# Cross attention of sixteen heads: the next exponential moved ahead of the last copy of turned probabilities, the third copy moved to VectorE

**Profile.** One profiled execution on the slowest core, in us unless ns is written; L12 is line 12 of the kernel. 1 busy time (PEld: TensorE's weight loads), 2 busy tenths in 40 slices (PEclk: granted clock), 3 DMA queues, 4 the chain that ended last, 5 costly groups with the idle time before them and its releaser, 6 DMA issues. The chain is left out here.

```text
span 8968.7 us, 183945 instructions
## 1 busy us (share of the span) xinstructions
PE 7625.4 (85%) x51030; PEld 4648.4 (52%) x51380; DVE 6324.4 (71%) x14691; ACT 4826.7 (54%) x17929; POOL 2573.4 (29%) x3429
## 2 busy tenths in 40 slices
PE   2299888889899998998599938998999788888896
PEld 1165544446566665554366525665454444444464
DVE  7877688886444344998777655765674788888787
ACT  0066366665333333666477616774222677777663
POOL 3356222223100000222422242223000333333466
PEclk5589999996899999999799978999999999999996
DMA  0000000000000000000000000000000000000000
GB/s 24 2 3 6 4 0 0 0 0 5 24 1 1 1 1 6 0 0 1 6 0 0 3 6 4 0 0 14 1 0 10 9 0 0 0 0 0 3 3 21
DMA packets 48307, 35.41 MB, mean 4 GB/s; under 512 B 26518, under 2 KB 42926, under 8 KB 47481
## 3 DMA queue, kind: packets, MB, share of 16 engines
q1 hardware_dynamic: 48121, 32.96, 1.3%
HBM read 28.74 MB, written 4.19 MB: 4 GB/s over the span
## 5 line engine op out<-in xcount | busy, mean ns | idle before, releaser
L1290 PEld LDWEIGHTS l_moe_y<-l_moe_wd,l_moe_hg 128*128 128x128 f32 x5888 | 735.7, 193 | 338.2 <-DVE l_moe_hg L1470 208.1
L1290 PE MATMUL l_moe_y<-l_moe_wd,l_moe_hg 128*128 128x128 f32 x5888 | 821.2, 283 | 32.6 <-DVE l_moe_hg L1470 23.8
L2687 ACT ACTIVATE l_attn_prob<-l_attn_score,l_attn_negmax 128x128 f32<-128x128 f32 x2048 | 731.0, 383 | 150.4 <-DVE l_attn_negmax L2814 150.3
L1263 PE MATMUL l_moe_u<-l_moe_xT,l_moe_wu 128*128 128x512 f32 x1472 | 766.9, 603 | 12.4 <-issue 12.4
L1347 ACT ACTIVATE l_moe_h<-l_moe_u,l_moe_ub 128x512 f32<-128x512 f32 x576 | 394.2, 687 | 687.8 <-PE l_moe_u L1263 687.5
L1470 DVE TENSOR_TENSOR l_moe_hg<-l_moe_h,l_moe_g 128x512 f32<-128x512 f32 x512 | 351.9, 687 | 580.9 <-ACT l_moe_h L1347 578.2
L499 ACT ACTIVATE l2x_a_prob<-l2x_a_score,l2x_a_negmax 128x128 f32<-128x128 f32 (+1 forms) x2048 | 680.8, 352 | 80.8 <-DVE l2x_a_negmax L617 80.7
L2567 PE MATMUL l_attn_score<-l_attn_kd,l_attn_qk 128*128 128x512 f32 x1024 | 526.0, 595 | 0.0
L1217 POOL TENSOR_TENSOR l_moe_rstd<-l_moe_rstd,keep_minus_half 128x4 f32<-128x4 f32 x32 | 34.3, 1073 | 1664.0 <-DVE l_moe_rstd L1495 1664.0
L2687 ACT ACTIVATION_READ_ACCUMULATOR l_attn_prob<-l_attn_score,l_attn_negmax 128x1 f32 x2048 | 453.6, 221 | 0.0
L354 PE MATMUL l_attn_turned<-keep_ident,l_attn_prob 128*128 128x128 f32 x2048 | 335.9, 287 | 132.4 <-ACT l_attn_prob L499 130.0
(11 more groups left out here) (476 smaller groups left out, 20241.9 us busy)
## 6 DMA issues: line engine op xcount, KB each, us to landing
out<-keep_x SPq DMA_DIRECT2D x1, 4096.0 KB, 15.9
l_xattn_kin<-in_ctxT SPq DMA_DIRECT2D x128, 19.2 KB, 2.0
l_moe_wu<-in_l_moe_wu SPq DMA_DIRECT2D x1, 2304.0 KB
l_moe_wd<-in_l_moe_wd SPq DMA_DIRECT2D x1, 2304.0 KB
l_xattn_cin<-in_ctxT SPq DMA_DIRECT2D x64, 19.2 KB, 1.9
l2x_ctx_c<-in_ctx SPq DMA_DIRECT2D x1, 1232.0 KB
l_compress_wck<-in_l_attn_wck SPq DMA_DIRECT2D x1, 1024.0 KB, 5.1
l_compress_wcv<-in_l_attn_wcv SPq DMA_DIRECT2D x1, 1024.0 KB, 7.2
```

The source lines that it names most:

```text
L1263: pe.matmul(u_b[(p * J + j) % 2][:], wu[:, j, :], xT[p][:], start=True, stop=True).then_inc(sem["up_ready"], 1)
L1290: mm = pe.matmul(y_b[:, s, :], hg[(p * J + j) % 2][:, s * S:(s + 1) * S], wd[:, j, :], start=(j == 0 and s == 0 and not gate_bias), stop=( ...
L2687: i = act.activation(prob[b][:, j, :], score[b][:, j, :], ACT.Exp, bias=negmax[b][:, j:j + 1], accum_out=sums[p][:, b, 4 * j + c:4 * j + c ...
```

**Starting point.**

- time, median of three runs: 8950.94 us
- the profiled execution's own time: 8970.48 us
- its span: 8968.7 us
- PE busy / DVE busy / ACT busy / POOL busy, whole span: 85% / 71% / 54% / 29%
- 8500 to 8750 us (layer 3's cross attention): PE / DVE / ACT / POOL busy: 244.18 / 204.02 / 171.93 / 169.99 us of 250.00
- granted TensorE clock there: 1.00 of full speed
- ScalarE's copy of a turned group (L971), whole kernel: x512, 290.7 us, 591 ns each

**Task.**

```python
qh = (q @ Wq + bq).reshape(B, LQ, HEADS, D_K).transpose(0, 2, 1, 3)
kh = (k @ Wk + bk).reshape(B, LKV, HEADS, D_K).transpose(0, 2, 1, 3)
vh = (v @ Wv + bv).reshape(B, LKV, HEADS, D_K).transpose(0, 2, 1, 3)
scores = jnp.einsum('bhqd,bhkd->bhqk', qh, kh) * scale
attn = jax.nn.softmax(scores, axis=-1)
out = jnp.einsum('bhqk,bhkd->bhqd', attn, vh)
concat = out.transpose(0, 2, 1, 3).reshape(B, LQ, D_MODEL)
return concat @ Wo + bo
...
x = _layernorm(x + _L0_xattn_ref(x, ctx_512, ctx_512, ...), axis=-1)
...
x = _layernorm(x + _L3_xattn_ref(x, ctx_512, ...), axis=-1)
```

**Modification.** The next sequence's exponential is issued on ScalarE ahead of the copy of the last turned group (group 3) instead of behind it. The copy of the third group (group 2) is issued by VectorE, between its shift and its residual, with a semaphore of its own, `pT_third`; the waits of TensorE are renumbered to it. In the diff the loops around the copies are unchanged.

```diff
-                   "probs_turned pT_copied pv_done ..."
+                   "probs_turned pT_copied pT_third pv_done ..."
...
             def turn_probs(n, p, c):
                 if c == 0:
                     pe.wait_ge(sem["probs_ready"], n + 1)
-                reach(pe, sem["pT_copied"], n * 4 + c - 1)
+
+                if c == 0:
+                    reach(pe, sem["pT_third"], n)
+                else:
+                    reach(pe, sem["pT_copied"], n * 3 + c - 1)
...
             def weigh(n, p, c):
-                pe.wait_ge(sem["pT_copied"], n * 4 + c + 1)
+                if c == 2:
+                    pe.wait_ge(sem["pT_third"], n + 1)
+                else:
+                    pe.wait_ge(sem["pT_copied"], n * 3 + (c + 1 if c < 2 else 3))
...
         @block.scalar
...
                 if within(n, 1, count):
                     copy_v(n + 1, 1 - p)
-                copy_pT(n, p, 2)
-                copy_pT(n, p, 3)
                 if within(n, 1, count):
                     exps(n + 1, 1 - p)
+                copy_pT(n, p, 3)
...
         @block.vector
...
+            def copy_pT(n, p, c):
+                dve.wait_ge(sem["probs_turned"], n * 4 + c + 1)
+                reach(dve, sem["pv_done"], n * 4 + c - 1)
+                dve.tensor_copy(pT[c % 2][:], turned[c % 2][0:keys]).then_inc(sem["pT_third"], 1)
...
                 if nxt:
                     maxima(n + 1, 1 - p)
                     shift(n + 1, 1 - p)
+                copy_pT(n, p, 2)
                 if last:
                     residual(n - 1, 1 - p, nxt)
                 inverse(n, p)
```

More of the change, by code:

```diff
@@ L757, in row_attention @@
                    "qk_copied v_copied kd_ready scores_ready max_ready shifted probs_ready halved quartered "
-                   "probs_turned pT_copied pv_done inv_step inv_ready inv_turned invT_copied oT_ready "
+                   "probs_turned pT_copied pT_third pv_done inv_step inv_ready inv_turned invT_copied oT_ready "
                    "xb_ready r_ready stats_ready mv_ready var_ready rstd_ready normed")
```

**Outcome.** Run time went up by 4.2%.

| | before | after |
|---|---|---|
| time, median | 8949.29 us (4 runs, 8945.4 to 8951.36) | 9324.11 us (4 runs, 9321.82 to 9331.96) |
| span of the profiled execution | 8968.7 us | 9320.0 us |
| mean time from one maximum to the next, layer 0 / layer 3 | 6.55 / 6.27 us | 8.91 / 9.14 us |
| granted TensorE clock, layer 0's cross attention (440 to 862 us / 440 to 1010 us) | 0.92 | 0.77 |
| granted TensorE clock, layer 3's cross attention (8421 to 8817 us / 8570 to 9160 us) | 0.98 | 0.71 |

The kernel is slower: ratio 1.0421, 95% interval 1.0403 to 1.0439, 375 us. The mean times are the stretch from the first to the last of the 64 maxima of a layer, by 63; their growth, (2.36 + 2.87) x 63 = 329 us, is nearly all of the 351 us that the profiled spans differ by.

What follows compares the result with a forecast made beforehand. The prediction took the cross attentions' loop to be VectorE's tail plus TensorE's stretch, both full. It summed 0.75 less 0.05, so 0.70 us x 128 = 90 us, on 8951: 9041 us, likeliest between 8995 and 9075.

Steps and rivals of the forecast that it cites:

- VectorE hands TensorE the inverse just in time: Cross attentions, VectorE's tail: the third copy between shift and residual makes inverse and turn 0.65 to 0.8 us later per sequence.
- two terms: Per sequence: inverse later by 0.65 to 0.8 us, taken as 0.75, less 0.05 for an earlier scaling of the output.
- The earlier end of the exponential buys nearly nothing: ScalarE: exponential ends 1.5 us earlier, but TensorE takes up the next turned probabilities only 0.34 us after its old end.
- The last copy, put behind the exponential, is hidden by the later turn: ScalarE's last copy, now behind the exponential, ends near 8603.7 us on the timeline; the later turn of the inverse hides it.
- The way to the other side: Sequence start: exponential held TensorE, turned inverse had slack; 0.3 us a sequence, 38 us less, 8913 us; faster by over 0.2%: 0.06.

**Why the prediction was wrong.**

The direction was right, the size was not: forecast were 9041 us and 0.70 us a sequence, measured 9324 us. The main cause of the outcome is a chain of two waits and TensorE's clock. VectorE's copy of the third group delays the inverse by about 0.8 us; the early exponential lets GpSimd halve the next probabilities just when VectorE spreads the inverted sums over the features (the inverse copy), and that copy then ends about 0.8 us later again. Together they leave TensorE idle for up to 1.6 us ahead of the turned inverse in a sequence at full clock, and the granted clock then swings between full and half: its mean in layer 3's cross attention fell from 0.98 to 0.71.

The parts, by the time from the first to the last maximum, both layers together: 808 us before, 881 us with the whole change but GpSimd's halving held back until VectorE has made the inverse copy, 972 us with the whole change and TensorE's wait filled with unread matmuls, 1137 us with the change as it was made.

| part of the 329 us | size |
|---|---|
| VectorE's copy in front of residual and inverse (881 less 808) | 73 us |
| inverse copy held up by GpSimd's halving, at full clock (972 less 881) | 91 us |
| TensorE at half clock for part of the stage (1137 less 972) | 165 us |

The first part is the balance of about 0.7 us in each sequence, of six dips of the clock, and of a slow start of layer 0 in the profiled execution before the change, four sequences of 10.57 us, that the kernel with the halving held back doesn't have; without these some 17 us the part would be about 90. The second part is what the hold-up costs when the clock is full throughout; the third is what is left, and so depends on this order. The rest of the 375 us is outside these stretches: by the profiled spans 22 us (351 less 329), 8.5 between the two layers and 13.6 behind the last maximum, and most of the other 24 is that the profiled execution before the change was itself 21 us longer than the median.

Point by point:

- *VectorE hands TensorE the inverse just in time, and a copy in front of it comes off the loop in full, 0.70 us a sequence.* Right in the mechanism. The copy took 0.69 us and TensorE's new wait was 0.80 us. With GpSimd's halving held back, a sequence in the steady part of layer 3 took 6.95 us in the mean against 6.22 before, 0.73 more, and the whole run took 9065.73 us, inside the forecast range. That the figure came out so well is partly luck, as two terms were too small and cancel. From the end of the shift to the end of the inverse copy it took 2.11 us in the mean of layer 3 instead of 1.20, so 0.91 more where 0.65 to 0.8 was forecast: the copy waited 0.21 to 0.36 us for the turned group, not 0.05. And 0.18 us came back on the way from there to the next maximum, not 0.05.
- *The earlier end of the exponential buys nearly nothing.* Not right for the kernel, and this is the first step that failed: the earlier end was followed only to TensorE, which takes up the probabilities on the loop. GpSimd takes them up as well. It had sat idle until the old exponential ended, and its 1.54 us halving now starts 1.36 us instead of 2.84 us behind the end of the shift, right across VectorE's inverse copy. That copy then takes up to 1.03 us instead of 0.23 to 0.29 in the sequences at full clock (it is held up in 84 of the 128), and ends 0.09 us behind the halving. Starting the halving after the copy, with everything else as in the change, brought it back to 0.23 us in all 128 sequences and the kernel from 9324 to 9066 us.
- *Nothing was said of the clock; the sum took full speed for granted.* This is the second step that failed, and the larger miss. Before the change the clock was 1.00 in the whole of layer 3's steady part, with TensorE busy 244 of 250 us. After it TensorE was busy 3.3 to 3.8 us of 5 at full clock, and the clock fell to 0.50; sequences of 7.6 to 7.9 us alternate with ones of 8.8 to 10.6 us. Filling TensorE's wait with matmuls that nobody reads held the clock at 1.00 and took the two layers from 1137 to 972 us, though the inverse copy stayed at 1.03 us.
- *The last copy, put behind the exponential, is hidden by the later turn.* Right in the whole change, where TensorE waits longer for the inverse than for this copy. With the exponential moved alone it isn't hidden: the last weighing waited 0.62 us for it, and the kernel took 9022.22 us, against 8957.52 us for the kernel before beside it.
- *The way to the other side, up to 0.34 us a sequence won from the early exponential,* didn't come: moved alone, it cost 65 us.

The traces show VectorE's instruction and GpSimd's halving finishing one behind the other where they met: the inverse copy after the change and, with the halving held back, the norm (1.06 us instead of 0.35). It goes the other way round too: with only the third copy moved, the norm began 0.13 us ahead of the halving and took its 0.34 us, and the halving took 1.61 us instead of 1.54. The recorded starts don't settle who is held up, though: with only the exponential moved, a norm that began 0.09 us ahead of the halving took 1.72 us and ended behind it. By the Trainium skill, "SBUF — State Buffer", section "Who interferes with whom", VectorE and GpSimd share a pair of SBUF ports that one instruction holds to its end, and copies and tensor-scalar operations of VectorE may ask for it while reductions don't. This case agrees: in the kernel after, 61 of the 128 reductions that make the sums began while a halving ran and took 0.47 us like the others, and the copy of the third group, whose source lies in PSUM, took 0.69 us also in the two sequences where a halving was already running. By "TensorE: Matmul & The Clock Gate" of the Trainium skill, section "A second HAM failure mode: psum-queue depth-cycling", frequent short idle spells between groups of matmuls can make the clock swing between its two levels. The swings here, with waits of 1.6 us, and their absence once the waits were filled, agree with it.

Not settled is how much of the 165 us belongs to which wait. A single wait, 0.80 us in front of the inverse or 0.62 us in front of the last weighing, left the clock at 0.99 to 1.00; no run has the hold-up of the inverse copy without VectorE's third copy, so what it does alone is not shown.

**What to carry to other kernels.**

When an instruction is moved earlier, list every engine that waits for its result, not only the one on the critical path, and see what each will run on top of: a GpSimd operation let loose 1.5 us early cost 258 us here, the clock's share with it, and one wait on GpSimd took it back. Where TensorE is nearly saturated at full clock, price a new wait in two steps, first the wait and then whether the clock holds: here 0.70 us a sequence was forecast for the first and 0.73 measured, and the clock cost 165 us, as much again as the copy and the hold-up together. A wait filled with matmuls that nobody reads is a quick experiment to tell the two apart.

**What the runs showed of the hardware.**

- The clock can swing in steady state without a long pause of TensorE: after the change the longest wait ahead of the turned inverse is 1.6 us, and TensorE was busy 3.27 us of 5 before the clock fell. One wait of 0.80 us a sequence gave only three short dips in a layer, one of 0.62 us none once the clock had risen.
- At half clock the sequence took 10.57 us, and the waits vanished: TensorE busy 5.00 us of 5. That fits a swing that keeps itself up, as the slow engine shows no gaps and the fast one does: with the gaps filled at full clock it was gone (clock 1.00, 7.63 to 7.87 us a sequence).
- VectorE's copy from SBUF of 128x128 elements took 0.23 us alone and 1.03 us when the halving was already running; its end followed the halving's by 0.09 us.
